# Attention scores from two fp32r parts in 48 rows, with two heads stacked on rows 0 and 64 of TensorE's array

## The chip, the core and the metric

The kernel runs on one core of one Trainium2 chip. The metric is the device time of one execution in microseconds (us), the median of three runs. TensorE (PE) multiplies, VectorE (DVE), ScalarE (ACT) and GpSimd (POOL) do the elementwise work, and SyncE (SP) issues every DMA.

## The reference, cut to what matters

```python
x = L0_attn_x                        # (4, 2048, 256), float32
xn = _layernorm(x)
x = x + _L0_attn_ref(xn, ...) + _L0_ffn_ref(xn, ...)
xn = _layernorm(x)
x = x + _L1_attn_ref(xn, ...) + _L1_ffn_ref(xn, ...)

def _L0_attn_ref(x, w_qkv, w_out, b_out):      # 16 heads of 16 channels
    q, k, v = split(einsum('bsd,ed->bse', x, w_qkv))   # per head; rope on q and k
    scores = einsum('bhqd,bhkd->bhqk', q, k) / sqrt(16)
    attn = softmax(scores, axis=-1)
    out = einsum('bhqk,bhkd->bhqd', attn, v)
    return einsum('bsd,ed->bse', out, w_out) + b_out
```

Of the whole, the softmax attention of the first layer is what the change is about: 4 x 16 = 64 heads, each with 2048 queries and 2048 keys of only 16 channels. The second layer's attention is a recurrence (a scan over time) and no softmax over keys.

## The kernel before, in words

There are three phases, and all engines meet at the end of each (`end_phase`).

**First phase** (`run_dense` over `SEG1`, 16 steps of 512 tokens): normalise, project, and write q and k after rope to DRAM. Since a plain fp32 matmul is split by the hardware, q and k are cut by hand into three bf16 parts, high, middle and low. For each of four blocks j of 128 channels a step does this: DVE multiplies by the cosine and shuffles (`rotate`), POOL adds the sine part, ACT copies the high part out (`split_hi`, line 724 through `copy`), DVE subtracts it (`remainder`, line 979), ACT copies the middle part (`split_mid`), POOL subtracts again for the low part (`low`, line 1203), and SP stores the three parts (line 373). On DVE the order in a step is rotate 0, 1, 2, remainder 0, rotate 3, remainder 1, then the norm of the next 512 tokens, then remainder 2 and 3.

**Second phase** (attention, `run_heads`, head by head, 64 heads, a loop of 20 turns with three heads each). q and k of a head lie as a stack of 96 rows of bf16: six products of parts (high x high, high x middle, and so on) are summed by one matmul. Two more rows of the query stack hold the high and low part of minus the row maximum, against rows of ones in the key stack, so that a score matmul of 98 rows gives scores with the maximum already taken off. For each head there are two sets of score matmuls:

- `max_scores` (line 593) puts 128 queries on the output rows, 512 keys on the columns, and DVE reduces each bank to a maximum (line 1013). There are 16 tiles x 4 = 64 for a head.
- `scores` (line 600) puts 128 keys on the rows and 512 queries on the columns, and ACT takes the exponential (line 804) into `probs`. There are again 16 x 4 = 64.
- `weigh` (line 615) multiplies `probs` of two key tiles by v with a column of ones, in fp32, eight matmuls with four of them side by side in 32-column strips of the array.

`scores` uses three PSUM banks in turn (`NST = 3`), `max_scores` four, `weigh` one. All PE instructions are in one written order: for each key tile kt and c = 0 to 3, a `max_scores` of a later head, a `scores` of this head, and after c = 1 of every odd kt (`WEIGH_AT`) one `weigh`. The maxima run ahead by four tiles (`AHEAD = 4`): while head j is at kt = 12, DVE and PE begin the tiles of head j+2, and those of head j+1 are complete. At that point DVE turns the maxima of head j+1 into two rows in four small operations (`shift_rows`, stages 0 to 3, lines 1023 to 1031), one after each of the four maxima of the tile. SP waits for stage 3 and moves the result by eight DMAs into the two extra rows of the query stack (`load_neg`, line 404). PE waits for these before the first instruction of head j+1, of either kind:

```python
def head(turn, j):
    pe.wait_ge(neg_loaded[j % 3], (turn + j // 3) * 128 + 128)
    for kt in range(KT):
```

At kt = 2 ACT copies the finished head before (`copy_output`, line 724, `o_head`), and SP stores it with four DMAs (line 422). At the end of a head SP issues the 12 DMAs of the stack of the head three further on (`load_stack`, lines 391 and 395).

**Third phase** (`SEG3`, 16 steps): the output projection, the second layer. Its matmuls (line 532) are of the type fp32r.

## Time and profile before

| | us |
|---|---|
| median of three runs | 4193.63 (4192.41 to 4196.5) |
| span of the profiled execution | 4191.7 |
| first phase | 0 to about 504 |
| attention, first maximum to last copy | 522.9 to 3396.6 |
| second layer | about 3397 to 4191.7 |
| PE busy / DVE busy / ACT busy over the span | 3821.5 / 3517.2 / 2513.4 |

The profiled execution's own time is taken as its span; it lies 1.9 us under the median. In the rows, an engine's busy time is the union of its instructions. A PE row's duration runs from the start of the matmul to the modelled end of its pipeline, so what matters is the distance between starts. "x8" means eight instructions in a row merged into one line with their common length.

### The profile page before, as it was taken

The numbers are of one execution on the slowest core, as the hardware profiler recorded it, in microseconds if no ns is written. First come the engines' busy times: TensorE is split into PE (matmuls) and PEld (weight loads), VectorE is DVE, ScalarE is ACT, GpSimd is POOL, SyncE is SP. The second block draws the span as 40 slices with busy tenths as digits, with TensorE's granted clock in tenths as the row PEclk, the third lists the DMA queues.
The fourth block names the chain that finished last, engine by engine and source line by source line (L and its number), as shares of the span: only waits on it lengthen the run. The fifth ranks groups of instructions, "written<-read, shape, count | busy, mean of one in ns | idle before, by whom it ended". The sixth has DMA issues, their size and how long they took to land.

```text
span 4191.7 us, 65869 instructions
## 1 busy us (share of the span) xinstructions
PE 3821.5 (91%) x20944; PEld 1720.1 (41%) x20944; DVE 3517.2 (84%) x6409; ACT 2513.4 (60%) x4810; POOL 773.6 (18%) x480
## 2 busy tenths in 40 slices
PE   6777699999999999999999999999999968787775
PEld 4555423333333333333333333333333337666664
DVE  6777598888888888888888888888888728888886
ACT  2333247777777777777777777777777734333332
POOL 5666510000000000000000000000000015555655
PEclk9898879999999999999999999999999989998997
DMA  3222210000000000000000000000010021111100
GB/s 115 88 87 84 77 56 19 19 26 18 25 19 18 26 18 19 26 18 25 19 18 26 18 19 26 18 25 19 18 26 18 11 63 41 41 43 56 41 30 21
DMA packets 119548, 144.96 MB, mean 35 GB/s; under 512 B 32423, under 2 KB 93095, under 8 KB 119203
## 3 DMA queue, kind: packets, MB, share of 16 engines
q1 hardware_dynamic: 119459, 143.96, 11.5%
q8 instruction: 33, 0.54, 0.1%
q14 instruction: 56, 0.46, 0.0%
HBM read 91.96 MB, written 51.38 MB: 34 GB/s over the span
## 4 chain that ended last, share of the span: by engine, by line
PE 66%; issue 12%; POOL 10%; ACT 4%; POOLq 4%; DVE 3%; DVEq 1%; DMA 1%; SPq 0%; ACTq 0%
PE psum L615 23%; PE psum L593 21%; PE psum L600 20%; ACT probs L804 2%; POOL o L1286 2%; POOL r_cos L1199 2%; POOLq L1198 2%; PE psum L532 1%; POOL o_lo L1256 1%; POOL x_in L1206 1%; POOLq L1268 1%; POOLq L1270 1%; ACT o_head L724 1%; POOL a_raw L1246 1%; DVE o L1165 1%
## 5 line engine op out<-in xcount | busy, mean ns | idle before, releaser
L1013 DVE TENSOR_REDUCE max_part<-psum 128x1 f32<-128x512 f32 x4096 | 2512.5, 680 | 318.2 <-PE psum L593 318.2
L804 ACT ACTIVATE probs<-psum 128x512 f32<-128x512 f32 x4096 | 2069.4, 626 | 739.6 <-PE psum L600 739.6
L593 PE MATMUL psum<-k_stk,q_stk 96*128 96x512 bf16 x4096 | 1572.1, 384 | 26.5 <-DMA k_stk<-scratch_k 22.9
L600 PE MATMUL psum<-q_stk,k_stk 98*128 98x512 bf16 x4096 | 1554.7, 380 | 18.7 <-ACT probs L804 14.8
L615 PE MATMUL psum<-probs,v_head 128*32 128x512 f32 x8192 | 985.0, 598 | 1.1 <-ACT probs L804 1.1
L593 PEld LDWEIGHTS psum<-k_stk,q_stk 96*128 96x128 bf16 x4096 | 400.1, 98 | 849.5 <-issue 447.4
L600 PEld LDWEIGHTS psum<-q_stk,k_stk 98*128 98x128 bf16 x4096 | 395.7, 97 | 643.6 <-ACT probs L804 376.2
L1232 POOL COPY v_head<-v_all 128x256 f32 (+1 forms) x64 | 25.6, 402 | 2681.4 <-ACT o_head L724 2681.4
L615 PEld LDWEIGHTS psum<-probs,v_head 128*32 128x32 f32 x8192 | 213.8, 109 | 435.2 <-issue 434.8
L724 ACT ACTIVATE parts<-r_cos 128x512 bf16<-128x512 f32 x128 | 79.1, 630 | 322.8 <-POOL r_cos L1199 283.8
L506 PE MATMUL psum<-ident,xn 128*128 128x128 f32 x256 | 60.6, 412 | 164.6 <-DVE xn L937 164.3
L1286 POOL TENSOR_TENSOR o<-q,state 128x512 f32<-128x512 f32 x64 | 124.1, 1968 | 24.8 <-DVE state L1161 24.8
L513 PE MATMUL psum<-xn_t,w_qk 128*128 128x512 f32 x256 | 115.5, 604 | 6.0 <-DMA wf_v<-in_wf_v 6.0
L506 PEld LDWEIGHTS psum<-ident,xn 128*128 128x128 f32 x256 | 46.7, 212 | 175.0 <-DVE xn L937 125.9
L881 ACT ACTIVATE aw<-aw 128x32 f32<-128x32 f32 x16 | 3.7, 229 | 182.4 <-DVEq L1131 182.3
L724 ACT ACTIVATE o_hi<-o 128x2048 fp32r<-128x2048 f32 x16 | 30.6, 1913 | 131.9 <-DVE o L1165 131.9
L532 PE MATMUL psum<-w_hi_o,o_hi 128*128 128x256 f32 x256 | 74.4, 291 | 36.0 <-POOL o_lo L1256 20.3
L1165 DVE SCALAR_TENSOR_TENSOR o<-gate,o 128x2048 f32<-128x2048 f32 x16 | 66.6, 4165 | 38.2 <-POOL o L1286 38.2
L1197 POOL TENSOR_TENSOR r_sin<-r_sin,sin_t 128x512 f32<-128x512 f32 x64 | 82.2, 1285 | 82.3 <-DVE r_sin L975 82.3
L1203 POOL TENSOR_TENSOR parts<-r_cos,parts 128x512 bf16<-128x512 f32 x64 | 74.1, 1158 | 88.1 <-ACT parts L724 86.9
L1199 POOL TENSOR_TENSOR r_cos<-r_cos,r_sin 128x512 f32<-128x512 f32 x64 | 85.2, 1332 | 9.6 <-issue 0.9
L1256 POOL TENSOR_TENSOR o_lo<-o,o_hi 128x2048 fp32r<-128x2048 f32 x16 | 73.3, 4579 | 67.2 <-ACT o_hi L724 67.2
(145 smaller groups left out, 3690.9 us busy)
## 6 DMA issues: line engine op xcount, KB each, us to landing
q_stk<-scratch_q SPq DMA_DIRECT2D x384, 64.0 KB, 2.2
k_stk<-scratch_k SPq DMA_DIRECT2D x384, 64.0 KB, 2.2
scratch_q<-parts SPq DMA_DIRECT2D x32, 384.0 KB, 2.9
scratch_k<-parts SPq DMA_DIRECT2D x32, 384.0 KB, 3.0
scratch_o<-o_head SPq DMA_DIRECT2D x256, 34.0 KB
x_in<-in_x SPq DMA_DIRECT2D x16, 512.0 KB, 3.6
scratch_x<-x_in SPq DMA_DIRECT2D x16, 512.0 KB, 2.9
q_stk<-neg_t SPq DMA_DIRECT2D x512, 1.0 KB, 1.7
```

What stands on the lines that cost most here:

```text
L513: last = mm(dst, weights[:, kt, cols], moving[:, kt, offset:offset + CH], start=(kt == 0), stop=(kt == n_k - 1))
L532: last = mm(dst, stationary(i, k).bitcast(F32R), moving(m, k).bitcast(F32R), start=(n == 0), stop=(n == len(pairs) - 1))
L593: mm(psum[:, NST + c, :], q_stk[j][0:ROWS, tile * P:(tile + 1) * P], k_stk[j][0:ROWS, c * 512:(c + 1) * 512], start=True, stop=True).then_ ...
L600: mm(psum[:, n % NST, :], k_stk[j % 3][0:ROWS + 2, kt * P:(kt + 1) * P], q_stk[j % 3][0:ROWS + 2, c * 512:(c + 1) * 512], start=True, stop ...
L615: last = mm(psum[32 * c:32 * c + 32, 7, :], v_head[j % 3][:, kt, :], probs[kt % NP][:, c * 512:(c + 1) * 512], start=(kt == 0), stop=(kt = ...
L724: return nc.scalar.activation(dst, src, ACT.Copy)
L804: nc.scalar.activation(probs[kt % NP][:, c * 512:(c + 1) * 512], psum[:, n % NST, :], ACT.Exp, scale=HD ** -0.5).then_inc(st_free[n % NST], 1)
L1013: v.tensor_reduce(max_part[g_off % 3][:, tile, c:c + 1], psum[:, NST + c, :], AX.X, ALU.max)\
L1165: v.scalar_tensor_tensor(o2[:, :, :].rearrange("p j t -> p (j t)"), gate2[:, :, :].rearrange("p j t -> p (j t)"), 1.0, o2[:, :, :].rearran ...
L1199: g_.tensor_tensor(r_cos[j][:, :], r_cos[j][:, :], r_sin[j][:, :], ALU.add).then_inc(rot_ready, 1)
L1256: g_.tensor_tensor(o2_lo[:, :, :].bitcast(F32R), o2[:, :, :], o2_hi[:, :, :], ALU.subtract).then_inc(o2_ready, 1)
L1286: last = g_.tensor_tensor(o2[:, j, :], q2[c % 2][:, j, :], state[c % 2][:, j, :], ALU.mult)
```

## The change

- q and k are kept as two fp32r parts, high and low, each of four bytes, in place of three bf16 parts. The stack of a head has three products (high x high, high x low, low x high), 48 rows in place of 96. `remainder` and `split_mid` go, `low` follows `split_hi`.
- Two heads share a buffer: head 0 of the pair on rows 0 to 49, head 1 on rows 64 to 113. There are two such buffers (`NSTK = 2`) in place of three of one head.
- The work goes in units: a unit is half of the queries (1024) of both heads of a pair. There are 64 units, as there were 64 heads, with the same 64 + 64 matmuls of 512 columns and the same 64 reductions and 64 exponentials. c now also chooses the head: maxima take head c % 2, scores the other one. Within a kt the order is max 0, score 0, score 1, max 1, (weigh), max 2, score 2, score 3, max 3, so that neighbours always lie in different halves of the array's rows.
- The rows of the maxima now lie in two stacks, so `load_neg` has 16 DMAs for a unit in place of eight for a head, each of eight rows of 128 bytes in place of 16 rows of 64 bytes. `load_stack` has 12 DMAs for two heads in place of 12 for each, with rows twice as long in bytes.
- The loop has 5 turns of 12 units. The reciprocals of the last two heads' sums are taken at the start of the third phase, in place of one.

```diff
-NPARTS = 3
-ROWS = 6 * HD
+NPARTS = 2
+ROWS = 3 * HD
+NU = 64
...
-        NSTK, NP, NST = 3, 4, 3
-        q_stk = [sb(f"q_stk{j}", [P, S], BF16) for j in range(NSTK)]
-        k_stk = [sb(f"k_stk{j}", [P, S], BF16) for j in range(NSTK)]
-        v_head = [sb(f"v_head{j}", [P, KT, 2 * HD]) for j in range(NSTK)]
+        NSTK, NOUT, NP, NST = 2, 3, 4, 3
+        q_stk = [sb(f"q_stk{j}", [P, S]) for j in range(NSTK)]
+        k_stk = [sb(f"k_stk{j}", [P, S]) for j in range(NSTK)]
+        v_head = [sb(f"v_head{j}", [P, 2, KT, 2 * HD]) for j in range(NSTK)]
...
+        PERIOD = 12
+        LOOP = (NU - 4) // PERIOD
+
+
+        def run_units(eng, unit):
+            unit(0, 0)
             with eng.Fori(0, LOOP) as turn:
-                for j in (1, 2, 3):
-                    head(turn, j)
+                for j in range(1, PERIOD + 1):
+                    unit(turn, j)
             for j in (1, 2, 3):
-                head(LOOP, j)
+                unit(LOOP, j)
+
+
+        def buffer(j):
+            return j // 2 % NSTK
+
+
+        def query_column(j):
+            return j % 2 * (S // 2)
+
+
+        def max_head(c):
+            return c % 2
+
+
+        def max_chunk(s, c):
+            return 2 * (s % 2) + c // 2
+
+
+        def score_head(c):
+            return 1 - c % 2
...
-            def load_stack(g, j):
-
-                for part0, n, row in ((0, 3, 0), (0, 2, 3 * HD), (0, 1, 5 * HD)):
-                    for i in range(n):
-                        src = scratch_q[part0 + i, bass.ds(g * HD, HD), :]
-                        sp.dma_start(q_stk[j][row + i * HD:row + (i + 1) * HD, :], src).then_inc(stk_loaded[j], 16)
-                for part, n, row in ((0, 3, 0), (1, 2, 3 * HD), (2, 1, 5 * HD)):
-                    for i in range(n):
-                        src = scratch_k[part, bass.ds(g * HD, HD), :]
-                        sp.dma_start(k_stk[j][row + i * HD:row + (i + 1) * HD, :], src).then_inc(stk_loaded[j], 16)
-
-            def load_neg(count, j):
-                sp.wait_ge(shift_stage, count)
-                for quad in range(4):
+            def load_stack(pair, j):
+
+                for head in range(2):
+                    rows = bass.ds((2 * pair + head) * HD, HD)
+                    for part, row in ((0, 0), (0, HD), (1, 2 * HD)):
+                        sp.dma_start(q_stk[j][64 * head + row:64 * head + row + HD, :], scratch_q[part, rows, :])\
+                            .then_inc(stk_loaded[j], 16)
+                    for part, row in ((0, 0), (1, HD), (0, 2 * HD)):
+                        sp.dma_start(k_stk[j][64 * head + row:64 * head + row + HD, :], scratch_k[part, rows, :])\
+                            .then_inc(stk_loaded[j], 16)
+
+            def load_neg(turn, j):
+                sp.wait_ge(shift_stage, turn * (PERIOD * 4) + 4 * (j + 1))
+                q0 = query_column(j)
+                for head in range(2):
                     for half in range(2):
-                        row = q_stk[j][ROWS + half:ROWS + half + 1, :].rearrange(
-                            "p (t q i) -> p q t i", q=4, i=32)[:, quad]
-                        base = 32 * quad + KT * half
-                        sp.dma_start(row, neg_t[j][base:base + KT, :]).then_inc(neg_loaded[j], 16)
+                        row = 64 * head + ROWS + half
+                        dst = q_stk[buffer(j)][row:row + 1, q0:q0 + S // 2].rearrange("p (t q i) -> p q t i", q=4, i=32)
+                        for quad in range(4):
+                            base = 32 * quad + KT * half + KT // 2 * head
+                            sp.dma_start(dst[:, quad], neg_t[j % 3][base:base + KT // 2, :]).then_inc(neg_loaded[j % 3], 16)
...
+            def unit(turn, j):
                 if j > 0:
                     store_output(turn, j - 1)
                 if exists(turn, j + 1):
-                    load_neg(turn * (3 * 4) + 4 * (j + 2), (j + 1) % 3)
-                if exists(turn, j + 3):
+                    load_neg(turn, j + 1)
+                if j % 2 and exists(turn, j + 3):
 
                     n = score_number(j, KT, 0) - 1
                     sp.wait_ge(st_full[n % NST], score_count(turn, n) + 1)
-                    load_stack(turn * 3 + (j + 3), j % 3)
-
-            run_heads(sp, head)
+                    load_stack(turn * (PERIOD // 2) + (j // 2 + 2), buffer(j))
...
-            def max_scores(turn, g_off, tile, c):
-
-                j = g_off % 3
-                if tile == 0 and c == 0:
-                    pe.wait_ge(stk_loaded[j], (turn + g_off // 3) * (12 * 16) + 12 * 16)
-                pe.wait_ge(mx_free[c], turn * (3 * KT) + (KT * g_off + tile + OPEN))
-                mm(psum[:, NST + c, :], q_stk[j][0:ROWS, tile * P:(tile + 1) * P],
-                   k_stk[j][0:ROWS, c * 512:(c + 1) * 512], start=True, stop=True).then_inc(mx_full[c], 1)
+            def max_scores(turn, u, tile, c):
+
+                if u % 2 == 0 and tile == 0 and c == 0:
+                    pe.wait_ge(stk_loaded[buffer(u)], (turn * (PERIOD // 4) + (u // 4 + 1)) * (12 * 16))
+                pe.wait_ge(mx_free[c], turn * (PERIOD * KT) + (KT * u + tile + OPEN))
+                rows = slice(64 * max_head(c), 64 * max_head(c) + ROWS)
+                q0, k0 = query_column(u) + tile // 2 * P, max_chunk(tile, c) * 512
+                mm(psum[:, NST + c, :], q_stk[buffer(u)][rows, q0:q0 + P].bitcast(F32R),
+                   k_stk[buffer(u)][rows, k0:k0 + 512].bitcast(F32R), start=True, stop=True).then_inc(mx_full[c], 1)
 
             def scores(turn, j, kt, c):
 
                 n = score_number(j, kt, c)
                 pe.wait_ge(st_free[n % NST], score_count(turn, n) + OPEN)
-                mm(psum[:, n % NST, :], k_stk[j % 3][0:ROWS + 2, kt * P:(kt + 1) * P],
-                   q_stk[j % 3][0:ROWS + 2, c * 512:(c + 1) * 512], start=True, stop=True).then_inc(st_full[n % NST], 1)
+                rows = slice(64 * score_head(c), 64 * score_head(c) + ROWS + 2)
+                q0 = query_column(j) + c // 2 * 512
+                mm(psum[:, n % NST, :], k_stk[buffer(j)][rows, kt * P:(kt + 1) * P].bitcast(F32R),
+                   q_stk[buffer(j)][rows, q0:q0 + 512].bitcast(F32R), start=True, stop=True).then_inc(st_full[n % NST], 1)
...
-            def head(turn, j):
-                pe.wait_ge(neg_loaded[j % 3], (turn + j // 3) * 128 + 128)
+            def unit(turn, j):
+                pe.wait_ge(neg_loaded[j % 3], (turn * (PERIOD // 3) + (j // 3 + 1)) * (16 * 16))
                 for kt in range(KT):
-                    g_off, tile = max_tile(j, kt)
-
-                    for c in range(4):
-                        if exists(turn, g_off):
-                            max_scores(turn, g_off, tile, c)
-                        scores(turn, j, kt, c)
-                        if c == WEIGH_AT and kt % 2:
+                    u, tile = max_tile(j, kt)
+                    more = exists(turn, u)
+
+                    for half in range(2):
+                        if more:
+                            max_scores(turn, u, tile, 2 * half)
+                        scores(turn, j, kt, 2 * half)
+                        scores(turn, j, kt, 2 * half + 1)
+                        if more:
+                            max_scores(turn, u, tile, 2 * half + 1)
+                        if half == 0 and kt % 2:
...
-                    copy(parts[j][:, 0, :], r_cos[j][:, :]).then_inc(hi_ready, 1)
-
-                def split_mid(j):
-                    act.wait_ge(rem_ready, turn * (4 * NC) + (4 * c + j + 1))
-                    copy(parts[j][:, 1, :], r_cos[j][:, :]).then_inc(mid_ready, 1)
+                    copy(parts[j][:, 0, :].bitcast(F32R), r_cos[j][:, :]).then_inc(hi_ready, 1)
...
-                def remainder(j):
-                    dve.wait_ge(hi_ready, turn * (4 * NC) + (4 * c + j + 1))
-                    v.tensor_tensor(r_cos[j][:, :], r_cos[j][:, :], parts[j][:, 0, :], ALU.subtract).then_inc(rem_ready, 1)
-
                 dve.wait_ge(lo_ready, turn * (4 * NC) + (4 * c + OPEN))
                 rotate(0)
                 rotate(1)
                 rotate(2)
-                remainder(0)
                 rotate(3)
-                remainder(1)
                 if there(segment, c + 1):
                     norm(turn, c + 1)
-                remainder(2)
-                remainder(3)
...
-                    pool.wait_ge(mid_ready, turn * (4 * NC) + (4 * c + j + 1))
-                    g_.tensor_tensor(parts[j][:, 2, :], r_cos[j][:, :], parts[j][:, 1, :], ALU.subtract).then_inc(lo_ready, 1)
+                    pool.wait_ge(hi_ready, turn * (4 * NC) + (4 * c + j + 1))
+                    g_.tensor_tensor(parts[j][:, 1, :].bitcast(F32R), r_cos[j][:, :], parts[j][:, 0, :],
+                                     ALU.subtract).then_inc(lo_ready, 1)
```

On PE, in the loop of the attention phase, around one `weigh` (`probs,v_head`). `k_stk,q_stk` is a `max_scores`, `q_stk,k_stk` a `scores`. Before:

```order
L593 MATMUL psum<-k_stk,q_stk 128x512
L600 MATMUL psum<-q_stk,k_stk 128x512
L593 MATMUL psum<-k_stk,q_stk 128x512
L600 MATMUL psum<-q_stk,k_stk 128x512
L615 MATMUL psum<-probs,v_head 32x512 x8
L593 MATMUL psum<-k_stk,q_stk 128x512
L599 REGISTER_ALU
L600 MATMUL psum<-q_stk,k_stk 128x512
```

The same place in the changed kernel:

```order
L620 MATMUL psum<-k_stk,q_stk 128x512
L629 MATMUL psum<-q_stk,k_stk 128x512
L626 REGISTER_ALU
L629 MATMUL psum<-q_stk,k_stk 128x512
L620 MATMUL psum<-k_stk,q_stk 128x512
L644 MATMUL psum<-probs,v_head 32x512 x8
L620 MATMUL psum<-k_stk,q_stk 128x512
L629 MATMUL psum<-q_stk,k_stk 128x512 x2
L620 MATMUL psum<-k_stk,q_stk 128x512
```

The number of matmuls between two `weigh` is unchanged, but the last before it is now a maximum, behind two scores, and the `weigh` keeps its place after half of an odd kt.

On SP, in the loop, from the four stores of a head's output to the load of a stack. Before:

```order
L422 DMA scratch_o<-o_head 17x512
L398 REGISTER_ALU
L404 DMA q_stk<-neg_t 1x16x32 x8
L432 REGISTER_ALU
L391 ISA
L391 DMA q_stk<-scratch_q 16x2048
```

In the changed kernel, a unit without a stack load and the next one with it:

```order
L447 DMA scratch_o<-o_head 17x512
L420 REGISTER_ALU
L428 DMA q_stk<-neg_t 1x8x32 x16
L447 ISA
L447 DMA scratch_o<-o_head 17x512
```

```order
L420 REGISTER_ALU
L428 DMA q_stk<-neg_t 1x8x32 x16
L458 REGISTER_ALU
L413 ISA
L413 DMA q_stk<-scratch_q 16x2048 x2
```

The eight DMAs of the maxima have become 16, in every unit, and the 12 DMAs of a stack follow only in every second one.

## Rows read from the trace of the kernel before

**Rows 1.** The page: span of the profiled execution.

```profile
span 4191.7 us, 65869 instructions
```

**Rows 2.** Stages: busy us (count) of PE, PEld, DVE, ACT, POOL, clock, DMA.

```profile
900.00:1500.00 600.00, 597.51 (x3487) 204.57 (x3486) 535.61 (x928) 444.36 (x884) 5.23 (x13) 1.00 0.08 20
```

**Rows 3.** The page's costliest groups: busy us, mean ns of one, idle before.

```profile
L1013 DVE TENSOR_REDUCE max_part<-psum 128x1 f32<-128x512 f32 x4096 | 2512.5, 680 | 318.2 <-PE psum L593 318.2
L804 ACT ACTIVATE probs<-psum 128x512 f32<-128x512 f32 x4096 | 2069.4, 626 | 739.6 <-PE psum L600 739.6
```

**Rows 4.** Timeline of ACT, mid attention: start, length, count, idle before.

```profile
1498.22 4.03 ACT L804 ACTIVATE probs<-psum 128x512 f32<-128x512 f32 x8 [1.43 <-PE psum L600]
1503.67 1.08 ACT L804 ACTIVATE probs<-psum 128x512 f32<-128x512 f32 x2 [1.43 <-PE psum L600]
...
1509.59 4.03 ACT L804 ACTIVATE probs<-psum 128x512 f32<-128x512 f32 x8 [1.40 <-PE psum L600]
```

**Rows 5.** Timeline of ACT near the end, where no maxima are left.

```profile
3350.56 4.03 ACT L804 ACTIVATE probs<-psum 128x512 f32<-128x512 f32 x8 [1.19 <-PE psum L600]
```

**Rows 6.** Timeline of PE at the same place.

```profile
3350.14 0.82 PE L600 MATMUL psum<-q_stk,k_stk 98*128 98x512 bf16 x3
...
3353.49 1.92 PE L615 MATMUL psum<-probs,v_head 128*32 128x512 f32 x16
3355.35 0.82 PE L600 MATMUL psum<-q_stk,k_stk 98*128 98x512 bf16 x3
```

**Rows 7.** Timeline of DVE, mid attention: from kt 12 on.

```profile
1487.07 1.89 DVE L1013 TENSOR_REDUCE max_part<-psum 128x1 f32<-128x512 f32 x3 [0.58 <-PE psum L593]
...
1490.96 0.20 DVE L1031 STREAM_TRANSPOSE neg_t<-neg_hl 128x32 bf16<-128x32 bf16 x1
...
1498.01 4.87 DVE L1013 TENSOR_REDUCE max_part<-psum 128x1 f32<-128x512 f32 x8 [0.58 <-PE psum L593]
```

**Rows 8.** Timeline of SP: the eight DMAs of the maxima.

```profile
1491.18 4.94 SPq L404 DMA_DIRECT2D q_stk<-neg_t  x8
```

**Rows 9.** DMAs by line: ns of issue min/median/max; us to landing.

```profile
L404 SPq DMA_DIRECT2D q_stk<-neg_t x512: 503/589/1181, 566.3 to 3346.6; - x171
...
DMA to landing us min/median/max: 1.6/1.7/2.6
...
L391 SPq DMA_DIRECT2D q_stk<-scratch_q x384: 315/352/787, 514.8 to 3265.8; - x192
...
L422 SPq DMA_DIRECT2D scratch_o<-o_head x256: 228/246/326, 623.1 to 3397.6; - x128
```

**Rows 10.** Timeline of PE in the third phase: fp32r, in a stream and after a wait.

```profile
3701.04 0.39 PE L532 MATMUL psum<-xn_lo,w_hi_k 128*128 128x512 f32 x1
3701.27 0.39 PE L532 MATMUL psum<-xn_hi,w_lo_k 128*128 128x512 f32 x1
...
3703.76 0.39 PE L532 MATMUL psum<-w_hi_out,a_hi 128*128 128x256 f32 x1 [0.69 <-POOL a_lo L1251]
3703.99 0.28 PE L532 MATMUL psum<-w_lo_out,a_hi 128*128 128x256 f32 x1
3704.10 0.28 PE L532 MATMUL psum<-w_hi_out,a_lo 128*128 128x256 f32 x1
```

**Rows 11.** Stages of the third phase and the end of attention, columns as rows 2.

```profile
3516.00:3518.40 2.40, 0.00 (x0) 0.00 (x0) 2.20 (x1) 0.00 (x0) 2.40 (x2) 1.00 0.01 3
3518.50:3521.80 3.30, 3.30 (x15) 3.30 (x16) 3.30 (x4) 1.23 (x1) 0.00 (x0) 0.50 0.00 0
3522.00:3528.00 6.00, 5.71 (x35) 4.05 (x35) 5.42 (x15) 2.43 (x4) 4.61 (x1) 1.00 0.01 3
...
3345.00:3393.00 48.00, 41.55 (x218) 10.02 (x218) 6.55 (x1) 36.95 (x74) 0.00 (x0) 1.00 0.08 25
```

**Rows 12.** Timeline of DVE in the first phase: two remainders, one norm.

```profile
243.25 1.00 DVE L979 TENSOR_TENSOR r_cos<-r_cos,parts 128x512 f32<-128x512 f32 x1 [1.08 <-ACT parts L724]
...
246.07 0.69 DVE L979 TENSOR_TENSOR r_cos<-r_cos,parts 128x512 f32<-128x512 f32 x1 [0.57 <-ACT parts L724]
...
249.20 1.26 DVE L914 TENSOR_SCALAR nt<-nt 128x4 f32<-128x4 f32 x1
...
254.26 0.16 DVE L919 TENSOR_TENSOR nt<-nt 128x4 f32<-128x4 f32 x1
```

More of the change, by code:

```diff
@@ L87, in build @@
         r_sin = [sb(f"r_sin{j}", [P, CH]) for j in range(4)]
-        parts = [sb(f"parts{j}", [P, NPARTS, CH], BF16) for j in range(4)]
+        parts = [sb(f"parts{j}", [P, NPARTS, CH]) for j in range(4)]
         r_gate = [sb(f"r_gate{i}", [P, 512]) for i in range(2)]
@@ L653, in head @@
                                 weigh(turn, j - 1, KT // 2 - 1)
-            run_heads(pe, head)
+            run_units(pe, unit)
             weigh(LOOP, 3, KT // 2 - 1)
@@ L807, in copy_output, with unit @@
             def copy_output(turn, j):
-                act.wait_ge(o_stored[j % 3], turn * 64 + (64 * (j // 3) + OPEN_DMA))
-                act.wait_ge(pv_done[1], turn * (3 * KT // 4) + ((j + 1) * (KT // 4) + OPEN))
+                act.wait_ge(o_stored[j % 3], turn * (PERIOD // 3 * 64) + (64 * (j // 3) + OPEN_DMA))
+                act.wait_ge(pv_done[1], turn * (PERIOD * KT // 4) + ((j + 1) * (KT // 4) + OPEN))
                 copy(o_head[j % 3][:, :], psum[:, 7, :]).then_inc(po_free[j % 3], 1)
-            def head(turn, j):
+            def unit(turn, j):
                 for kt in range(KT):
@@ L832, in _ @@
             split_weight("ffn")
-            run_heads(act, head)
+            run_units(act, unit)
             copy_output(LOOP, 3)
@@ L1041, in _, with unit @@
                 tile_maxima(0, tile // KT, tile % KT)
-            def head(turn, j):
+            def unit(turn, j):
                 for s in range(KT):
@@ L1052, in head @@
                                 shift_rows(turn, g_off - 1, stage)
-            run_heads(dve, head)
+            run_units(dve, unit)
             dve.wait_ge(tanh_alpha, 1)
@@ L1223, in _, with unit @@
             for j in range(NSTK):
-                g_.memset(k_stk[j][ROWS:ROWS + 2, :], 1.0)
+                for row in (32, 96):
+                    g_.memset(k_stk[j][row:row + 32, :], 1.0)
             pool.drain().then_inc(ones_set, 1)
             for j in range(NSTK):
-                g_.memset(v_head[j][:, :, HD:], 1.0)
+                g_.memset(v_head[j][:, :, :, HD:], 1.0)
             pool.drain().then_inc(ones_set, 1)
-            def head(turn, j):
-                pool.wait_ge(po_free[j % 3], turn + (j // 3 + OPEN))
-                g_.tensor_copy(v_head[j % 3][:, :, 0:HD], v_all[:, bass.ds(turn * 3 + j, 1), :, :].squeeze(1)).then_inc(v_ready, 1)
+            def unit(turn, j):
+                if j % 2 == 0:
+                    pool.wait_ge(po_free[j % 3], turn * (PERIOD // 3) + (j // 3 + OPEN))
+                    g_.tensor_copy(v_head[buffer(j)][:, :, :, 0:HD],
+                                   v_all[:, bass.ds(turn * PERIOD + j, 2), :, :]).then_inc(v_ready, 1)
             for n, name in enumerate(weight_shapes):
@@ L1238, in _ @@
                                  ALU.subtract).then_inc(weights_split, 1)
-            run_heads(pool, head)
+            run_units(pool, unit)
             end_phase(pool, 2)
```

83 lines of the change are left out of this document (39 added, 44 removed).

## The prediction

> **What bounds the kernel now.** I began with the stages: in the attention phase PE is busy for 597.5 of 600 us [rows 2], DVE for 535.6, ACT for 444.4. PE looks like the bound and halving its score work like the gain. The timelines say how far that carries. ACT's trains of eight exponentials (two key tiles, one `weigh`) start 5.45 us apart, and 5.92 where the copy of a finished head comes between [rows 4]. So a head takes 7 x 5.45 + 5.92 = 44.07 us, and 64 of them are two thirds of the span [rows 1]. The reader should then look at the end of attention, where no maxima are left and PE has half the score matmuls: the same eight exponentials still take 5.21 us, from 3350.14 to 3355.35 [rows 6]. PE is no longer full there (41.6 of 48 us [rows 11]), nor is ACT (37 of 48). What holds is a ring. Scores have three banks, `weigh` stands in PE's order behind the eighth score, and the eighth score needs the bank that the fifth exponential frees. In numbers: score to exponential 0.42 (3350.14 to 3350.56 [rows 5, 6]); four more exponentials at (4.03 - 0.63) / 7 = 0.49 each, the fifth lasting 0.63 [rows 3, 5], done at 3353.15; `weigh` starts at 3353.49, 0.34 later; the next score comes 1.86 after that. The change keeps this ring whole. Taking matmuls off PE is worth at most 0.24 us of 5.45.
>
> **The change, part by part.**
>
> *Fewer rows, two heads side by side.* Time goes by columns, which stay 512. An fp32r matmul of 512 columns follows its neighbour after 0.23 us [rows 10]. Whether two in different row halves run together no row shows; column strips do: the 16 records of a `weigh` fit into 1.86 us, 0.12 each. I take it that they do. PE then needs 8 x 0.23 + 1.86 = 3.7 us for two key tiles and waits in the ring.
>
> The Trainium skill, "TensorE: Matmul & The Clock Gate", Part 3 (row/col tiling), says that matmuls on different row groups run concurrently and that a weight load overlaps a running matmul only if its row group differs. By that rule the 0.23 of the second of each pair costs nothing, as in my sum; without it the sum would be rival 2's.
>
> *fp32r in the ring.* After a wait, the first fp32r matmul is followed by the next after 0.23 us where the stream then has 0.11 to 0.12 [rows 10]: 0.11 us of weight load lies open. The ring has two such places, the first score after `weigh` and the eighth. P = 5.21 + 0.22 = 5.43 us. Bounds: 5.21 if nothing is open, 5.65 if the loads of both halves queue. A unit is 8 x 5.43 + 0.47 (the copy, 5.92 - 5.45) = 43.91, only 0.16 less than a head. DVE does not bind: eight maxima take 4.87 [rows 7]. The copy of v for two heads falls on POOL, busy for 5 of 600 us [rows 2]; the stack's 12 DMAs are issued at the end of a unit and needed twelve key tiles, some 32 us, later.
>
> *Twice the DMAs for the maxima.* This is the largest term. Let T be the end of the `weigh` at kt = 11. Before, DVE restarts at 1487.07, so T = 1486.65, and stage 3 ends at 1491.16 = T + 4.51 [rows 7]. SP then issues eight DMAs, (4.94 - 0.59) / 7 = 0.62 us apart, and the last lands 1.7 after its start [rows 8, 9]: T + 10.6. PE comes to the next head at about two periods and four matmuls, T + 11.8. It is hidden, with 1.2 us to spare. After: stage 3 at T + 4.62, 16 issues. Their spacing with 8 rows of 128 bytes isn't in the trace. Upper end 0.62, the same pattern. Lower end 0.40, the stack's 16 rows of 4096 bytes (0.352 plus 0.05 between). 17 rows take 0.246 and 16 take 0.352 [rows 9], so bytes and rows are not what is paid. I take 0.57, close to the row that is most like it. The last starts at 4.64 + 15 x 0.57 = T + 13.19 and lands at T + 14.89. PE is there at T + 11.3 and has come from the `weigh` that ended at T + 10.86; everything, maxima too, queues behind its wait. So 4.03 us pass from that `weigh` to the restart. Then the third exponential starts 0.53 later, the fifth ends 0.98 + 0.63 after that, `weigh` starts 0.45 later (0.34 and the open load) and takes 1.86: 4.45. That period is 8.48 instead of 5.43, **+3.05 us per unit** (+3.8 at 0.62, +0.5 at 0.40).
>
> The Trainium skill, "DMA: Bandwidth & Descriptors", "Why a DMA increments its semaphore by 16 and not by 1", says that a DMA runs on the largest number of engines up to 16 that divides both sides' slowest dimension: 16 for 16 rows, 1 for 17, 8 here. If issue time follows it between the rows above, eight engines save about 0.05, an estimate that gives 0.57 too; the trace doesn't test it.
>
> *The clock after the gap.* PE is empty for some 3.4 us in that wait. In the third phase an empty 2.4 us was followed by 3.3 us of work at 1.2 GHz (granted 0.50), then 2.4 GHz again [rows 11]. If the half clock covers just that time, it costs the restart's latency and the first third of a `weigh`, 0.5 us; if it lasts through the `weigh`, 2.3. I take +1.2 per unit. Near the end of attention PE waits in the same ring, is busy for 41.6 of 48 us and keeps clock 1.00 [rows 11], so I expect no fall within a unit.
>
> *First phase.* Two remainders leave DVE's order ahead of the norm: 1.00 + 1.08 and 0.69 + 0.57 of wait [rows 12], 3.3 us of a step, 16 steps, 53 us at best. But the norm's small operations took up to 1.26 us while POOL worked and 0.16 after it stopped [rows 12], and an earlier norm lies under more of POOL's work. Bounds 0 and 53; I take 25.
>
> *Ends.* The first unit's own eight more DMAs +4; ten periods without maxima at 5.43 instead of 5.21, +2.
>
> Sum: 63 x (-0.16 + 3.05 + 1.2) = +258; -25; +6. 4191.7 + 239 = 4431 for the profiled span, which lay 1.9 under the median: **4433 us**.
>
> **Rivals.**
>
> 1. *The other side: the issue is cheap and the loads are hidden.* P = 5.21, spacing 0.40: unit 42.15; maxima land at T + 12.2, 1.8 us after the `weigh`, then 4.23: +0.8. 42.95 is 1.1 under a head, x 63 = -70; with -25, 4100. It decides at a spacing of about 0.47 with P = 5.21; with P = 5.43 the attention can't win at any spacing seen. For it: 0.352 for 16 rows. Against: the eight measured issues of nearly this form.
> 2. *Row halves don't run together, or their loads queue.* Together: 16 x 0.23 + 0.1 + 0.11 + 1.86 = 5.75, unit 46.5, the wait adds 2.5, the clock 1.2, so +6.1 x 63 - 25: 4560. Loads only: P = 5.65, 4520.
> 3. *The issue is somewhat cheaper* (0.45): the maxima land at T + 13.1, +1.25, a gap too short for the clock: +1.1 x 63 - 25: 4240. At 0.40 the attention is even, and with the first phase the whole is within 0.2%.
> 4. *The clock doesn't come back.* At 1.2 GHz the period is about 5.43 + 1.86 + 0.4 = 7.7; +18 us for every unit that stays there; if all do, 5300. Against: the third phase came back in 3.3 us [rows 11].
> 5. *DVE becomes the bound*, what PE's full row suggests: 4.87 a period, 3870. [Rows 6] speak against it.
>
> **Chances and range.** The forecast, 0.55 (its own range 4340 to 4500); rival 2, 0.16; rival 3, 0.12, of which a third is no change; rival 1, 0.11; rival 4, 0.04; rival 5, 0.02. A change of 0.2%, 8 us, is about what can be told from none. Range 4220 to 4610. Faster 0.13, same 0.05, slower 0.82.
>
> **What would show it.** ACT's trains 5.4 us apart within a unit (5.75: rival 2; 5.2: rival 1) and one of about 8.5 to 10 at each start of a unit; 16 issues on SP that end after PE has come to the new unit, and PE idle with the DMA into `q_stk` as its releaser, 63 times; clock below 1.00 in the attention phase right behind those gaps; starts of a maximum and its neighbouring score a few ns apart; norms that end earlier in the first phase by less than 3.3 us. I am wrong if SP issues the small DMAs in under 0.45 us.

## The result, and the profile after

The changed kernel takes 4846.7 us (median of four runs, 4833.0 to 4861.4) against 4195.1 for the kernel before on the same chip: ratio 1.1551, interval 1.1527 to 1.1575. It is slower by 652 us where 239 were forecast, and lies outside the forecast range. First the page of the changed kernel, for [rows 3]: its span, and the groups of the maxima and the exponentials.

```profile
span 4844.7 us, 65087 instructions
...
L1031 DVE TENSOR_REDUCE max_part<-psum 128x1 f32<-128x512 f32 x4096 | 2518.6, 680 | 944.7 <-PE psum L620 944.7
L829 ACT ACTIVATE probs<-psum 128x512 f32<-128x512 f32 x4096 | 2077.0, 621 | 1369.9 <-PE psum L629 1365.7
```

DVE and ACT do the same work in the same time as before. Their idle time has grown by 626.5 and 630.3 us, and both wait for PE. The whole loss is therefore on PE's side of the attention phase. The stages say of what kind (columns as [rows 2]: stretch, us, busy us of PE, PEld, DVE, ACT and POOL, granted clock, DMA):

```profile
900.00:1500.00 600.00, 532.30 (x2852) 202.86 (x2848) 438.57 (x757) 364.64 (x723) 3.68 (x6) 0.86 0.13 20
```

```profile
1502.00:1506.90 4.90, 0.00 (x0) 0.00 (x0) 1.04 (x2) 0.87 (x2) 0.00 (x0) 0.95 0.01 2
1507.00:1513.50 6.50, 6.50 (x28) 2.47 (x28) 3.68 (x6) 3.06 (x6) 0.00 (x0) 0.52 0.00 0
1521.50:1538.00 16.50, 15.75 (x100) 6.37 (x96) 14.73 (x25) 12.19 (x25) 0.00 (x0) 1.00 0.01 4
1540.50:1544.30 3.80, 3.80 (x18) 0.71 (x18) 2.17 (x4) 1.35 (x3) 0.00 (x0) 0.55 0.00 0
```

There are two losses. PE stands empty at the start of a unit and then works at half clock. And the half clock comes back in the middle of the unit (1540.5 to 1544.3), where no gap stood before it. The timeline of ACT shows both, answering to [rows 4]:

```profile
1501.78 1.08 ACT L829 ACTIVATE probs<-psum 128x512 f32<-128x512 f32 x2 [1.43 <-PE psum L629]
1507.90 3.06 ACT L829 ACTIVATE probs<-psum 128x512 f32<-128x512 f32 x6 [5.03 <-PE psum L629]
1514.15 1.09 ACT L829 ACTIVATE probs<-psum 128x512 f32<-128x512 f32 x2 [3.20 <-PE psum L629]
...
1526.90 4.03 ACT L829 ACTIVATE probs<-psum 128x512 f32<-128x512 f32 x8 [1.44 <-PE psum L629]
1532.37 4.03 ACT L829 ACTIVATE probs<-psum 128x512 f32<-128x512 f32 x8 [1.44 <-PE psum L629]
1537.83 4.03 ACT L829 ACTIVATE probs<-psum 128x512 f32<-128x512 f32 x8 [1.43 <-PE psum L629]
1544.91 4.03 ACT L829 ACTIVATE probs<-psum 128x512 f32<-128x512 f32 x8 [3.06 <-PE psum L629]
```

At full clock the trains start 5.46 us apart (forecast 5.43). From 1537.83 to 1544.91 it is 7.08. The timeline of PE, answering to [rows 6], shows the same ring with its `weigh` at either clock, and then the wait of the next unit:

```profile
1535.40 1.92 PE L644 MATMUL psum<-probs,v_head 128*32 128x512 f32 x16
1537.26 0.49 PE L620 MATMUL psum<-k_stk,q_stk 48*128 48x512 f32 x1
1537.26 0.72 PE L629 MATMUL psum<-q_stk,k_stk 50*128 50x512 f32 x2
1537.60 0.62 PE L620 MATMUL psum<-k_stk,q_stk 48*128 48x512 f32 x2
1537.83 0.39 PE L629 MATMUL psum<-q_stk,k_stk 50*128 50x512 f32 x1
...
1541.05 3.36 PE L644 MATMUL psum<-probs,v_head 128*32 128x512 f32 x16
...
1561.02 0.77 PE L620 MATMUL psum<-k_stk,q_stk 48*128 48x512 f32 x1 [5.00 <-DMA q_stk<-neg_t]
```

The `weigh` takes 3.3 us in place of 1.86 and stands on the ring's chain: it makes 1.4 of the 1.6 us by which the ring grows, and most of the rest lies between the last score and the `weigh` (0.61 for 0.42). The maximum and the score after it start together (1537.26), the next pair 0.34 later and the third 0.23 after that (1537.60 to 1537.83). A pair thus passes in the time of one matmul in [rows 10], so the halves of the rows do work side by side. The wait of 5.00 us is that for the maxima, and SP's timeline gives its cause, answering to [rows 8, 9]:

```profile
1548.99 10.87 SPq L428 DMA_DIRECT2D q_stk<-neg_t  x16
```

```profile
L428 SPq DMA_DIRECT2D q_stk<-neg_t x1024: 634/635/1647, 579.8 to 3984.3; - x171
...
  PE psum L620: 261.1, 63
```

Sixteen DMAs take (10.87 - 0.635) / 15 = 0.68 us each from start to start, more than the 0.62 of those of before, which move the same 1024 bytes in 16 rows, and far from the 0.57 that the sum took. PE waited for them 63 times, 261 us in all.

Where the 653 us of the span went, from the copies of a finished output (64 in each trace): the first ends its wait 29 us later (651.4 against 622.3), from there to the last it is 3395.5 against 2773.7 us (+622, 9.87 per unit), and the rest is 2 us longer. The trace's clock events give 976 us of half clock between first and last copy in 211 stretches, where the kernel before had none.

### The profile page after: what moved, and what is told of

It reads as the page before. It is cut to its first block, busy times and chain, and to the rows that moved or that the text cites. A ratio compares the mean times of both kernels' runs of the same rounds, so it can differ in the third digit from the quotient of the medians.

```text
span 4844.7 us, 65087 instructions
## 1 busy us (share of the span) xinstructions
PE 4082.4 (84%) x20944; PEld 1944.7 (40%) x20944; DVE 3526.9 (73%) x6345; ACT 2488.0 (51%) x4746; POOL 770.9 (16%) x448
## 4 chain that ended last, share of the span: by engine, by line
PE 49%; SPq 13%; issue 12%; DVE 10%; ACT 6%; POOL 5%; DMA 3%; POOLq 2%; DVEq 1%; ACTq 0%
PE psum L644 20%; PE psum L629 15%; SPq L428 13%; PE psum L620 9%; ACT probs L829 5%; DMA q_stk<-neg_t 2%; POOL o L1308 2%; PE psum L549 1%; DVE max_part L1031 1%; PE psum L558 1%; POOL o_lo L1278 1%; DVE r_sin L1000 1%; DVE x_mix L982 1%; DVE nt L944 1%; DVE nt L946 1%
## 5 line engine op out<-in xcount | busy, mean ns | idle before, releaser
L629 PE MATMUL psum<-q_stk,k_stk 50*128 50x512 f32 x4096 | 1812.0, 500 | 144.1 <-ACT probs L829 142.9
L620 PE MATMUL psum<-k_stk,q_stk 48*128 48x512 f32 x4096 | 1623.9, 484 | 293.0 <-DMA q_stk<-neg_t 261.1
L644 PE MATMUL psum<-probs,v_head 128*32 128x512 f32 x8192 | 1304.5, 768 | 1.3 <-ACT probs L829 1.3
L620 PEld LDWEIGHTS psum<-k_stk,q_stk 48*128 48x128 f32 x4096 | 729.8, 200 | 949.5 <-issue 859.4
L629 PEld LDWEIGHTS psum<-q_stk,k_stk 50*128 50x128 f32 x4096 | 757.1, 198 | 796.0 <-ACT probs L829 768.7
L1253 POOL COPY v_head<-v_all 128x512 f32 (+1 forms) x32 | 19.6, 614 | 3241.2 <-ACT o_head L757 3241.2
L644 PEld LDWEIGHTS psum<-probs,v_head 128*32 128x32 f32 x8192 | 251.6, 128 | 606.0 <-issue 492.1
L757 ACT ACTIVATE parts<-r_cos 128x512 fp32r<-128x512 f32 x64 | 40.1, 626 | 283.2 <-POOL r_cos L1217 283.1
L1014 DVE SCALAR_TENSOR_TENSOR r_gate<-r_gate,psum 128x512 f32<-128x512 f32 x32 | 21.9, 687 | 108.5 <-PE psum L549 97.4
L549 PE MATMUL psum<-wf_v,k_act 128*128 128x256 f32 x256 | 83.3, 497 | 0.0
```

The costliest lines, as they stand in the source:

```text
L549: last = mm(dst[:, i * D:(i + 1) * D], stationary[:, kt, t0:t0 + P], weights[:, kt, :], start=(kt == 0), stop=(kt == n_k - 1))
L620: mm(psum[:, NST + c, :], q_stk[buffer(u)][rows, q0:q0 + P].bitcast(F32R), k_stk[buffer(u)][rows, k0:k0 + 512].bitcast(F32R), start=True, ...
L629: mm(psum[:, n % NST, :], k_stk[buffer(j)][rows, kt * P:(kt + 1) * P].bitcast(F32R), q_stk[buffer(j)][rows, q0:q0 + 512].bitcast(F32R), st ...
L644: last = mm(psum[32 * c:32 * c + 32, 7, :], v_head[buffer(j)][:, score_head(c), kt, :], probs[kt % NP][:, c * 512:(c + 1) * 512], start=(k ...
```

## The experiments

Periods below are those for two key tiles at full clock, from the starts of the `weigh`. "Half clock" is the time granted at 1.2 GHz between the first and the last copy of an output, summed from the trace's clock events.

| kernel | us | ratio to before (interval) | period | half clock us |
|---|---|---|---|---|
| before | 4194 to 4196 | 1 | 5.45 | 0 |
| changed | 4846.7 | 1.1551 (1.1527 to 1.1575) | 5.46 | 976 |
| e1, maxima 8 tiles ahead | 4514.5 | 1.0758 (1.0724 to 1.0792) | 5.45 | 580 |
| e2, before, 16 DMAs | 4646.8 | 1.1077 (1.1058 to 1.1095) | 5.45 | 427 |
| e3, e1 and weigh in each tile | 4175.0 | 0.9954 (0.9941 to 0.9967) | 2 x 2.65 | 147 |
| e4, weigh in each tile alone | 4696.9 | 1.1215 (1.1182 to 1.1248) | 2 x 2.63 | 730 |
| e5, e1, each maximum's matmul twice | 4508.6 | 1.0750 (1.0733 to 1.0766) | 5.92 | 82 |
| e6, e1, other pairing of heads | 5235.2 | 1.2484 (1.2465 to 1.2503) | 5.90 | 1836 |
| e7, e3, weigh one score earlier | 4203.8 | 1.0018 (1.0009 to 1.0027) | 2 x 2.61 | 167 |
| e8, before, weigh in each tile | 4307.3 | 1.0268 (1.0252 to 1.0283) | 2 x 2.85 | 0 |
| e9, e1, 114 rows | 4469.7 | 1.0653 (1.0635 to 1.0671) | 5.90 | 20 |
| e10, e1, 50 rows of one half | 6180.4 | 1.4705 (1.4637 to 1.4773) | none at full | 3792 |
| e11, e1 in bf16 | 4233.3 | 1.0100 (1.0083 to 1.0116) | 5.26 | 184 |
| e12, before, 50 rows | 4588.1 | 1.0953 (1.0909 to 1.0997) | 5.45 | 788 |

**The late maxima: e1 and e2.** Take the lateness away, and put it into the kernel before.

```diff
-        AHEAD = 4
+        AHEAD = 8
```

> The changed kernel with the maxima running ahead by eight tiles in place of four (one constant), so that the 16 DMAs of the maxima have some eleven us more before TensorE comes to the unit. Theory A (late maxima, and a clock that falls because of the gap they leave): no wait on the maxima, no gap, no fall of the clock in the attention; a unit of 8 x 5.46 + 0.47 = 44.2 us in place of 53.9, the whole about 4240. Rival R (the clock also falls inside the ring, without a gap): the wait goes, but stretches at half clock stay, one or two in a unit at 1.5 us each; a unit of 46 to 48, the whole 4350 to 4470.

```diff
-                        sp.dma_start(row, neg_t[j][base:base + KT, :]).then_inc(neg_loaded[j], 16)
+                        for part in range(2):
+                            lo = KT // 2 * part
+                            sp.dma_start(row[:, lo:lo + KT // 2], neg_t[j][base + lo:base + lo + KT // 2, :])...
```

> The kernel before, with each of the eight DMAs of the maxima cut into two of eight rows (same bytes), 16 for a head. Theory A: they are issued 0.62 to 0.69 us apart, the last lands 16.4 us after the weigh at kt = 11 while TensorE is there after 11.8, so each head gets 4.6 us longer plus what the clock costs after a gap of 4.3 us (1 to 3): a head of 49.7 to 51.7, the whole 4550 to 4670. Without any fall of the clock 4487. Rival: it is not the count of the DMAs that makes them late but the change's own form (four-byte rows, two stacks), then the whole stays under 4250.

In e1 PE no longer waits for the DMAs and 332 us come back, but 320 stay. The unit is 48.6 us where eight periods and a copy would be 44.1, and even rival R had it at 48 at most. ACT's timeline of e1 shows what fills the difference:

```profile
1542.79 4.03 ACT L829 ACTIVATE probs<-psum 128x512 f32<-128x512 f32 x8 [1.43 <-PE psum L629]
1548.27 4.03 ACT L829 ACTIVATE probs<-psum 128x512 f32<-128x512 f32 x8 [1.45 <-PE psum L629]
1555.35 4.03 ACT L829 ACTIVATE probs<-psum 128x512 f32<-128x512 f32 x8 [3.06 <-PE psum L629]
```

and PE's timeline at the same place shows that no wait stood before it, only a slow `weigh`:

```profile
1550.88 0.61 PE L620 MATMUL psum<-k_stk,q_stk 48*128 48x512 f32 x1
1551.42 3.44 PE L644 MATMUL psum<-probs,v_head 128*32 128x512 f32 x16
```

So the clock falls in the undisturbed ring: 580 us of it in 160 stretches. In e2 the reverse holds. Its ring keeps 5.45 and one period in each head is 12.53, after the wait that ACT's timeline shows:

```profile
1499.03 0.60 ACT L807 ACTIVATE probs<-psum 128x512 f32<-128x512 f32 x1 [5.02 <-PE psum L603]
1499.88 0.60 ACT L807 ACTIVATE probs<-psum 128x512 f32<-128x512 f32 x1 [0.26 <-PE psum L603]
```

Eight more DMAs alone cost the kernel before 7.1 us a head: a wait, and a half clock of 6.8 us behind it (427 us in 63 stretches). No stretch lies elsewhere. The DMAs of e2 have eight rows of 64 bytes, half the bytes of the changed kernel's, and SP takes the same 635 ns to issue one. What the clock loses behind a gap and what it loses in the ring are two things, and only the second needs the changed matmuls.

**Is it idle time in the ring? e5 and e6.** In e5 each maximum's matmul is issued twice. In e6 a score takes the head of the maximum beside it.

```diff
+                mm(psum[:, NST + c, :], q_stk[...], k_stk[...], start=True, stop=True)
                 mm(psum[:, NST + c, :], q_stk[...], k_stk[...], start=True, stop=True).then_inc(mx_full[c], 1)
```

> The kernel of e1 (maxima eight tiles ahead), with each maximum's matmul issued twice into the same bank, so that PE has eight more matmuls of 512 columns in a ring period and is idle for less of it. e1 had ring periods of 5.45 us at full clock and of 6.8 to 7.3 at half clock, 580 us of half clock in 160 stretches, and 4514.5 us. Theory A, the clock falls inside the ring because PE has gaps in it: the half clock in the attention phase goes below 100 us, a unit takes 44.1 to 45, and the time is 4240 to 4300. Theory B, it falls because two matmuls run at once in the two halves of the rows, whatever PE does otherwise: 500 us or more of half clock stay, the periods at half clock get longer by the added matmuls (7.3 + 0.9), and the time is 4520 to 4620.

```diff
-            return 1 - c % 2
+            return c % 2
```

> The kernel of e1 with the head of a score changed so that a maximum and its neighbouring score lie in the same half of the rows: they no longer run at once. Everything else, the counts, the banks and the DMAs, is as in e1. The maxima of one head are paired with scores of the same head; the output is summed under the other head's name. If the pairs ran together in e1, starts of neighbours go from 2 to 3 ns apart to 0.22, PE has 16 x 0.22 + 1.9 = 5.5 us of work in a ring period, and the period is 5.5 to 5.8 us (unit 44.5 to 46.5). Theory A (gaps of PE inside the ring let the clock fall): with PE full, the half clock is below 100 us and the time 4270 to 4390, faster than e1's 4514.5 although the array does half as much at once. Theory B (matmuls of 48 rows, or the type fp32r, are what lets the clock fall): 400 us or more of half clock stay, and the time is 4550 or more.

More matmuls keep the clock: e5 has 82 us of half clock for 580. They don't pay: I had expected the ring to stay as short (4240 to 4300 us), but it grows to 5.92, and the time is e1's. e6 missed what it was made for. With the order max, score, score, max, the second and third, and the fourth and the next first, still lie in different halves, so pairs still ran side by side, one place shifted. It lengthened the ring to 5.90 with no work added, and the half clock tripled. Its stages and those of e5:

```profile
900.00:1500.00 600.00, 576.65 (x2572) 219.34 (x2564) 396.24 (x680) 327.45 (x650) 3.07 (x5) 0.76 0.11 17
```

```profile
900.00:1500.00 600.00, 588.32 (x3960) 286.45 (x3958) 487.07 (x845) 404.07 (x804) 3.70 (x6) 0.99 0.14 20
```

PE reads busy for 577 and 588 of 600 us, nearly the same, and the clock is 0.76 and 0.99. Busy time doesn't tell them apart: at half clock the same matmuls fill more of it.

**Rows or type? e9 to e12.** e9 and e10 are one pair: all matmuls serial, the same number, columns and order, over 114 rows or over 48 and 50.

```diff
-                rows = slice(64 * score_head(c), 64 * score_head(c) + ROWS + 2)
+                rows = slice(0, 64 + ROWS + 2)        # e9; in e10: slice(0, ROWS + 2)
```

> The kernel of e1 (maxima eight tiles ahead) with every score and maximum matmul over rows 0 to 113 of the stacks, in fp32r, in place of 48 or 50 rows of one half: neighbours can't run at once. It leaves out what the scores of one head are: each is a sum over both heads, and the maxima aren't taken off (the rows of ones are zero). Counts, columns, banks and DMAs are those of e1. PE needs 16 x 0.23 + 0.22 + 1.9 = 5.8 us for two tiles, a unit about 47. Theory R, the clock falls inside the ring because few rows of the array work (48 or 50 instead of 98 before): the half clock, 580 us in e1, goes below 100 us, and the time is 4350 to 4450. Theory F, it falls because of the type fp32r or of the shape of the ring, whatever the rows: 1000 to 1900 us of half clock as in e6, which has nearly the same period of 5.9, and 4900 to 5250.

> The partner of e9: as e9, all matmuls of scores and maxima in one half of the rows, so that none run at once, but over 48 and 50 rows. It leaves out the second head of a pair: both heads of the output come from the first one's scores. The full-clock period should be that of e9 within 0.1 us (5.8). Theory R (few rows let the clock fall): half clock of 1500 us or more, time 5000 to 5400, far above e9. Theory F: the same half clock and time as e9, within 100 us.

The stages of e9 and of e10, in this order:

```profile
900.00:1500.00 600.00, 592.70 (x3188) 311.22 (x3192) 501.21 (x850) 408.65 (x812) 3.70 (x6) 1.00 0.14 20
```

```profile
900.00:1500.00 600.00, 600.00 (x2048) 295.61 (x2048) 330.06 (x544) 273.42 (x520) 2.46 (x4) 0.59 0.09 13
```

PE in e10 is never idle, has the same program but for the rows, and runs at 0.59. So for serial matmuls in fp32r fewer rows are enough to lose the clock. One thing differs besides: e9 has zeros in 18 of the 114 rows of its key stack, and no run tells what the values do. e10's periods lie nearly all between 8.03 and 10.69 us, so it went further than "1500 us or more". e9 came out 20 us above its range, since a period is 5.90 and not 5.8.

```diff
-   q_stk[buffer(j)][rows, q0:q0 + 512].bitcast(F32R)
+   q_stk[buffer(j)][rows, q0:q0 + 512].bitcast(BF16).rearrange("p (n two) -> p n two", two=2)[:, :, 1]
```

> The kernel of e1 with the scores and maxima as bf16 matmuls of the upper two bytes of each stack element, in the same rows, halves, banks and order: the products are less exact and the low parts are not what they should be, the work is the same in number and columns. It tells the type from the rows. Theory F (the type fp32r lets the clock fall): half clock below 100 us, ring period 5.2 to 5.45, unit 42.2 to 44.2, time 4110 to 4240. Theory R (few rows): 400 us or more of half clock stay, and the time is 4350 to 4520. If the open weight load of fp32r is real, the period at full clock drops from 5.45 to about 5.2 under both.

In bf16 the period at full clock is 5.26, so the open weight load of fp32r is real: 0.19 us, forecast 0.22 (a weight load takes 93 ns in e11 and 183 in e1, medians). The half clock drops from 580 to 184 us, in 50 stretches: neither 0 nor 400, between both theories. The same matmuls in a shorter ring are closer together, and this run doesn't say how much of the drop is that and how much the type. But e3 and e7 below keep fp32r and both halves, have rings of 5.30 and 5.22 us, and lose no more (147 and 167 us), so the type isn't needed for such a drop; their `weigh` is cut in two as well. Last, rows alone in the kernel before:

```diff
-                mm(psum[:, n % NST, :], k_stk[j % 3][0:ROWS + 2, ...], q_stk[j % 3][0:ROWS + 2, ...], ...)
+                mm(psum[:, n % NST, :], k_stk[j % 3][0:3 * HD + 2, ...], q_stk[j % 3][0:3 * HD + 2, ...], ...)
```

> The kernel before with one thing changed: its maxima take 48 of the 96 rows and its scores 50 of the 98, in bf16, one after the other, with the same counts, columns, order, banks and DMAs. It leaves out three of the six products of parts and the maxima in the exponent. Theory R, fewer rows are what lets the clock fall: PE, busy all the time as before, loses its clock as in e10: periods for two key tiles between 5.45 and 10.4 us, over 2000 us of half clock in the attention phase, and a time of 5300 to 6200. Rival: the falls belong to the type fp32r or to two stacked halves: clock 1.00 in the attention phase as before, period 5.45, and 4190.

Its stages, then one slow and one fast `weigh` in PE's timeline:

```profile
900.00:1500.00 600.00, 597.70 (x3070) 186.36 (x3069) 477.58 (x816) 398.48 (x780) 4.83 (x12) 0.87 0.07 19
```

```profile
1513.35 3.42 PE L615 MATMUL psum<-probs,v_head 128*32 128x512 f32 x16
1520.29 1.92 PE L615 MATMUL psum<-probs,v_head 128*32 128x512 f32 x16
```

PE is busy for 597.7 of 600 us, as in [rows 2], with the same matmuls of the same type in the same order, and 788 us run at half clock where there were none. The time is 4588 and not the 5300 that I expected, since the clock falls in 89 stretches and comes back. The direction is theory R's: fewer rows are enough, with no fp32r, no halves and no gap. They are not all that counts, since e5 has the same 48 and 50 rows and keeps its clock with more matmuls. By what measure rows and their number add up is left open.

**A shorter `weigh`: e3, e4, e7 and e8.** Four matmuls after each key tile in place of eight after two, with four semaphores for `probs`.

```diff
-                        if half == 0 and kt % 2:
+                        if half == 0:
...
-                for kt in (2 * pair, 2 * pair + 1):
+                for kt in (pair,):
```

> As the first (ahead by eight), with the weigh cut in two: one of four matmuls after half of every key tile in place of one of eight in every second. The ring then holds only one weigh of 0.93 us between backlogs of three exponentials (1.5 us) and four maxima (2.4 us). Theory A: the ring no longer binds, VectorE does with eight maxima in 4.8 us, a unit of about 39.9, the whole about 3970. Rival R: clock falls as before and a unit stays above 42. If the ring is not what holds the 5.46 us, nothing changes against the first.

> The changed kernel, maxima ahead by four, with the weigh cut in two. The maxima stay late, and as the units are shorter the wait is longer: the last DMA lands 16.6 us after kt = 11 while TensorE is there after 10. Unit about 46.5 us plus what the clock costs (theory A: about as much as in the changed kernel, 3 to 5): the whole 4520 to 4680. If the late maxima were not the cause of most of the loss, this would come near the third kernel.

> The kernel of e3 (maxima eight tiles ahead, a weigh of four matmuls in every key tile) with the weigh one score earlier: after score 0 of a key tile instead of after scores 0 and 1 and maximum 1. In e3 a tile took 2.65 us: exponential of score 2 after 0.57, done 0.62 later, the score that waits for its bank and its maximum, then 0.43 until the weigh starts and 0.99 of weigh, all in one chain. With the weigh ahead of the waiting score the chain is cut: 0.43 and 0.99 run while ACT works on the three filled banks, and PE's own work, 4 x 0.23 + 0.43 + 0.99 = 2.34, and DVE's four reductions in 2.48 are what is left. Expected: 2.50 us a tile, (2.65 - 2.50) x 1024 = 154 us less than e3's 4175: about 4025. Rival: PE then waits elsewhere (the weigh, too, needs maxima and banks behind it in order) and the tile stays at 2.6 to 2.65: 4140 to 4180. Second rival: the clock falls more often, as in e1: 4200 or more.

> Control: the kernel before, with the weigh of e3 (four matmuls in every key tile, four semaphores), nothing else. Before, PE is busy for 597.5 of 600 us in this phase. Theory A, PE's full row is its bound: each of the eight more entries into a weigh costs a little, the period for two tiles goes from 5.45 to 5.5 to 5.8 us and the time to 4230 to 4370. Theory B, the ring with its weigh is the bound of before too: the shorter weigh cuts it, two tiles take 5.3, and the time is about 4110.

e3 is the one version that beats both kernels, by only 0.46% against before (six runs from 4170 to 4206; the profiled one is the 4206). A tile takes 2.65 us, and the clock hardly falls while maxima run, as its stages show: of the 147 us, 92 lie in one stretch behind the last maximum (3316 to 3408).

```profile
900.00:1500.00 600.00, 538.06 (x3540) 185.60 (x3536) 553.41 (x941) 463.25 (x899) 4.32 (x7) 0.99 0.16 23
```

The expected 2.4 to 2.46 a tile was not reached. With three banks and four scores to a `weigh`, the fourth score after a `weigh` needs the bank of the first: 0.57 us to that one's exponential and 0.62 until it is done, 0.03 to start, 0.43 until the next `weigh` starts and 1.00 of `weigh` are 2.65. e7 moved the `weigh` by one score and found the same chain at 2.61, but its tile with the copy took 3.74 where e3 has 3.28, and it lost. e4 is 150 us faster than the changed kernel but keeps its wait for the maxima, and a half clock behind it in nearly every unit (730 us in 62 stretches). e8, the control, costs the kernel before 0.12 us a tile (2.85 for 2.73), as its theory A had it: there PE's row is full, and a shorter `weigh` in the ring gives nothing.

## Why the prediction was wrong, point by point

- **What bounds the kernel, and "this ring whole": held.** The ring kept its period to 0.03 us, although PE's score work was halved.
- **Row halves run together: held.** A stream steps 0.23 to 0.24 us for two matmuls of different halves.
- **fp32r load, P = 5.43: held.** 5.46, and e11's 5.26 prices the load at 0.19.
- **Twice the DMAs: the mechanism held, the size missed.** The term was "I take 0.57". Measured is 0.68, outside the bounds of 0.40 to 0.62: fewer rows per DMA made the issue dearer (635 ns for 589, in e2 as well), where I let it get cheaper. The rest of that sum fits: stage 3 ended 4.66 us after the `weigh` at kt = 11 (4.62 forecast), and from the `weigh` at kt = 15 to the restart it was 1561.02 - 1555.29 = 5.73 us where 4.03 was forecast. The difference is 15 x 0.11. With it the term is 5.73 + 4.45 - 5.46 = 4.7 per unit in place of 3.05.

  The Trainium skill, "DMA: Bandwidth & Descriptors", "Why a DMA increments its semaphore by 16 and not by 1", gives the number of engines that a DMA runs on, here eight for the sixteen of before. The estimate that I had drawn from it, that fewer engines are issued faster, does not agree with the trace: 635 ns against 589.
- **The clock after the gap: roughly held.** Forecast +1.2, bounds 0.5 and 2.3. The two periods at a unit's start average 10.39 and 7.74; less 5.46 + 5.46 + 0.47 and the 4.7 they leave 2.0.
- **"I expect no fall within a unit": this step failed.** The other six periods sum to 35.8 us where six times 5.46 is 32.8: 3.1 us per unit, or 193 us, that the sum has at nothing. The argument was the end of attention, where the same ring kept clock 1.00 [rows 11]. Those were matmuls of 98 rows. The same place, with no maxima left, reads so in the changed kernel, in e12 and in e9 (columns as [rows 2]):

```profile
3975.00:4043.00 68.00, 63.72 (x233) 18.60 (x232) 6.55 (x1) 37.60 (x75) 0.00 (x0) 0.70 0.06 18
```

```profile
3725.00:3770.00 45.00, 41.55 (x168) 8.53 (x166) 6.55 (x1) 27.91 (x56) 0.00 (x0) 0.73 0.08 27
```

```profile
3625.00:3668.00 43.00, 40.74 (x191) 14.21 (x190) 6.55 (x1) 32.29 (x65) 0.00 (x0) 1.00 0.08 27
```

  With 50 rows the clock is 0.70 there in fp32r and 0.73 in bf16, with 114 rows it is 1.00 as before. So the witness failed by its rows, and e1 shows that the changed kernel loses the clock in an unbroken ring with its maxima too: 3.4 us in the same six periods, 4.5 in the whole unit.
- **First phase: -25 forecast, nothing came.** In the step shown the norm starts 2.0 us earlier, but its small operations then lie under POOL's work, as the bound of 0 had it, and it reaches its last part at 257.48 where it was there at 256.04 before. DVE's timeline, for [rows 12]:

```profile
244.68 1.39 DVE L955 BATCH_NORM_STATS2 stats<-x_in 128x6 f32<-128x256 f32 x4
...
249.13 1.26 DVE L941 TENSOR_SCALAR nt<-nt 128x4 int32<-128x4 int32 x1
...
257.00 0.16 DVE L946 TENSOR_TENSOR nt<-nt 128x4 f32<-128x4 f32 x1
...
257.48 1.38 DVE L962 TENSOR_SCALAR xn<-x_in,mv,nt 128x256 f32<-128x256 f32 x4
```

  The first load of a stack starts at 516.7 us, 1.9 later than before.
- **Ends: +6 forecast, +31 measured.** The stack's loads are what I left out. Before the first maximum stand 12 DMAs of rows of 8 KB, which land after 6.2 and 8.0 us (medians of the whole run), and the first maximum is at 532.6 in place of 522.9. Then follow the first unit's DMAs, and 77 us of half clock up to the first copy where the kernel before has 44.

In sum, forecast and measured: ring -10 and +5; DMAs +192 and +296; clock behind the gap +76 and +126; clock in the ring 0 and +193; first phase and ends -19 and +31. That is 239 and 651 of 653.

Of the rivals, number 4 (the clock doesn't come back) was closest in its subject, but it looked for a unit that stays at half clock after its gap. What happened is a clock that falls and comes back, in nearly every unit.

The Trainium skill, "Perfetto Trace Analysis", "Matmul Optimizations", says that the matmul engine scales its power with utilization, and that matmuls should therefore be issued back to back. e10 and e12 narrow that down: PE is busy for 600.0 and 597.7 of 600 us in them, with nothing but matmuls one after the other, and was granted 0.59 and 0.87.

## What to carry to other kernels

When a ring of engines sets the period, taking work off TensorE gives no time, and it can cost the clock: look at the granted clock and at the rows of each matmul before halving them, for PE's busy share will not warn. Two small DMAs in place of one cost more than twice as much issue time, even when each moves half (e2), so ask where the queue's last one lands against the instruction that waits. A price taken from a row of the trace holds for the shape of that row, and the clock of a 98-row stream is no witness for a 48-row one.

## What the runs showed of the hardware that was not expected

- The same serial fp32r program was granted 1.00 over 114 rows and 0.59 over 48 and 50 rows (e9, e10), with PE busy for 593 and 600 of 600 us. In bf16 the kernel before went from 1.00 to 0.87 by fewer rows alone (e12).
- A DMA that scatters eight rows of 128 bytes into one takes SP 635 ns to issue (0.68 from start to start), and so does one of eight rows of 64 bytes (e2); sixteen rows of 64 bytes took 589 (0.62).
- Most of the norm's small DVE operations on 128x4 elements take 1.15 to 1.26 us while POOL works, and 0.16 once it has stopped (at 256.7 us in the step shown). Two DVE instructions less ahead of each of the norms were worth nothing.
